# A decoder layer on eight cores: the shared expert's first up projection made per tile of 128 tokens, with residuals, maxima and values in another order

**Profiler page.** The page is one execution under the profiler, slowest core; times in us unless marked ns, Lnnn a source line. Parts: engine busy times, 40 slices in busy tenths (PEclk is TensorE's granted clock), DMA queues, the critical chain, the costliest instruction groups (busy, mean ns, idle before and its releaser), DMA issues.

```text
span 58.7 us, 1273 instructions; the slowest of 8 cores (58.0 to 58.7 us)
## 1 busy us (share of the span) xinstructions
PE 52.2 (89%) x450; PEld 42.4 (72%) x450; DVE 42.4 (72%) x119; ACT 28.0 (48%) x68; POOL 26.1 (44%) x40
## 2 busy tenths in 40 slices
PE   4998699899967999499999689999999999999930
PEld 1332587789956845288786159999999999999920
DVE  0955369999999699993976752499997966844850
ACT  0470342499994970899589754404214124043000
POOL 5607590078968004999850996970080000000000
PEclk9999999999999999999999999999999999999999
DMA  0689799989999810000000000000000000000002
GB/s 0 174 213 144 204 275 319 307 270 303 310 306 352 306 69 6 0 0 0 17 0 0 0 0 0 0 0 11 0 0 0 0 0 0 0 0 0 0 21 68
DMA packets 1896, 5.39 MB, mean 92 GB/s; under 512 B 355, under 2 KB 1123, under 8 KB 1763
## 3 DMA queue, kind: packets, MB, share of 16 engines
q1 hardware_dynamic: 1597, 5.05, 29.9%
q10 hardware_dynamic: 294, 0.28, 1.7%
HBM read 5.20 MB, written 0.13 MB: 91 GB/s over the span
## 4 chain that ended last, share of the span: by engine, by line
PE 62%; DVE 14%; DMA 9%; issue 6%; POOL 2%; ACT 2%; SPq 1%; DVEq 0%; ACTq 0%
PE banks L789 23%; PE banks L850 14%; DMA kv<-in_kv 9%; DVE banks L922 5%; PE banks L708 4%; PE banks L726 4%; DVE state L930 4%; PE banks L699 4%; PE banks L689 2%; PE banks L573 2%; PE banks L670 2%; PE banks L646 2%; PE banks L612 2%; POOL prod L395 1%; ACT probs L508 1%
## 5 line engine op out<-in xcount | busy, mean ns | idle before, releaser
L546 ACT ACTIVATE silu<-banks 128x512 f32<-128x512 f32 x9 | 5.4, 598 | 14.0 <-PE banks L789 14.0
L789 PE MATMUL banks<-x_hi,w_in_hi 128*128 128x256 f32 x36 | 10.9, 303 | 0.0
L789 PE MATMUL banks<-x_hi,w_in_lo 128*128 128x256 f32 x36 | 10.1, 281 | 0.0
L789 PE MATMUL banks<-x_lo,w_in_hi 128*128 128x256 f32 x36 | 10.0, 282 | 0.0
L1088 DVE TENSOR_TENSOR hid<-banks,silu 128x512 f32<-128x512 f32 (+1 forms) x10 | 6.3, 635 | 5.0 <-ACT silu L546 3.7
L850 PE MATMUL banks<-w,hid 128*128 128x128 f32 x72 | 9.4, 275 | 0.0
L389 POOL TENSOR_TENSOR w_in_lo<-w_in,w_in_hi 128x512 fp32r<-128x512 f32 x6 | 7.6, 1271 | 3.6 <-DVE weight L1134 3.2
L850 PEld LDWEIGHTS banks<-w,hid 128*128 128x128 f32 x72 | 8.8, 191 | 0.0
L789 PEld LDWEIGHTS banks<-x_hi,w_in_hi 128*128 128x128 f32 x36 | 6.8, 189 | 0.1
L789 PEld LDWEIGHTS banks<-x_hi,w_in_lo 128*128 128x128 f32 x36 | 6.8, 190 | 0.0
L789 PEld LDWEIGHTS banks<-x_lo,w_in_hi 128*128 128x128 f32 x36 | 6.7, 188 | 0.0
(11 more groups left out here) (138 smaller groups left out, 98.4 us busy)
## 6 DMA issues: line engine op xcount, KB each, us to landing
w_in<-in_w_in SPq DMA_DIRECT2D x3, 768.0 KB, 10.4
w<-in_w SPq DMA_DIRECT2D x1, 1152.0 KB, 14.4
outp<-in_outp SPq DMA_DIRECT2D x1, 704.0 KB, 6.9
kv<-in_kv SPq DMA_DIRECT2D x1, 256.0 KB, 5.4
cross<-in_cross SPq DMA_DIRECT2D x1, 224.0 KB, 7.1
wqkv<-in_wqkv ACTq DMA_DIRECT2D x1, 192.0 KB, 5.5
x<-in_x SPq DMA_DIRECT2D x1, 128.0 KB, 2.8
out<-x SPq DMA_DIRECT2D x2, 64.0 KB, 1.6
```

Source lines behind the costliest of these rows:

```text
L546: act.activation(silu[:, e % 2], h1_bank[e % 2].rearrange("q (f n) -> q f n", f=FCH), ACT.Silu).then_inc(silu_done, 1)
L789: return mm(dst[:, TOK * f:TOK * f + TOK], w[:, e, which, 128 * f:128 * f + 128], x_part[:, :], start=start, stop=stop, skip_group_check=True)
```

**Timings so far.**

| what | value |
|---|---|
| time, median of 3 runs | 60.99 us (60.6 to 65.02) |
| the profiled execution | 60.69 us, span 58.7 us on its slowest core |
| span of the 8 cores | 58.0 to 58.7 us |
| PE busy | 52.2 us (89%) |
| DVE busy | 42.4 us (72%) |
| ACT busy | 28.0 us (48%) |
| POOL busy | 26.1 us (44%) |
| share of the chain that ended last | PE 62%, DVE 14%, DMA 9%, issue 6% |

**Computes.**

```
x = x + linear_attention(layernorm(x))            # state = retention*state + gamma * v k^T, 16 heads of 8
x = x + cross_attention(layernorm(x), ctx, mask)  # rope on q and k, softmax(q k^T / sqrt(8), causal + mask) v, Wo, bo
x = x + ffn(layernorm(x))

# ffn, with D = 128, FF = 256, 8 routed experts, top 2, one shared expert
gates  = sigmoid(xf @ Wg);  vals, idx = top_k(gates, 2);  w = scatter(vals / sum(vals))
shared = silu(xf @ Ws1) * (xf @ Ws3) @ Ws2
h      = silu(xf @ We1[e]) * (xf @ We3[e])
out    = (shared + sum_e w_e * (h_e @ We2[e])) / 3
```

**Change tried.**

- The first up projection goes tile by tile: for each tile four products with the high part of x, two with the low part and the two gate products, 128 columns at a time instead of 256.
- The residuals of cross attention go into PSUM ahead of the scores, into columns of banks 1 and 5 that the scores don't use. The values have other columns of the same banks.
- PE subtracts the maxima of pieces 0 and 1 (before: 0, 3 and 4); DVE those of 2, 3 and 4 (before: 1 and 2).
- The values of pieces 0 and 1 are one call, those of 3 and 4 another.
- ACT makes the high weights of two experts ahead of `km` (before: of one, behind it), and the two small `poison` operations, which DVE made. POOL makes the low weights of expert 1 ahead of the scales of q instead of behind them.

```diff
-PE_SHIFTS = (0, 3, 4)
+PE_SHIFTS = (0, 1)
-HIGH_EARLY, HIGH_MIDDLE, HIGH_LATE = 1, 5, 7
-LOW_EARLY, LOW_MIDDLE, LOW_FOLDED, LOW_NORM, LOW_POOL = 1, 2, 3, 5, 6
+HIGH_EARLY, HIGH_MIDDLE, HIGH_LATE = 2, 5, 7
+LOW_EARLY, LOW_FOLDED, LOW_NORM, LOW_POOL = 2, 3, 5, 6
-        y_bank = [bank[1][:, 0:128], bank[5][:, 0:128]]
+        y_bank = [bank[1][:, 384:512], bank[5][:, 384:512]]
-        cross_bank = [bank[3][:, 0:D], bank[2][:, 0:D]]
+        cross_bank = [bank[1][:, 256:256 + D], bank[5][:, 256:256 + D]]
...
             act.activation(wg_hi, wg, ACT.Copy).then_inc(w_hi_ready, 1)
             high_weights(range(HIGH_EARLY))
+            act.wait_ge(k_rot, 1)
+            for h in range(SIDES * PAIRS):
+                act.activation(km[:, :, h, :], by_batch(k_rope[:, :]), ACT.Copy, scale=head_mask[:, h:h + 1]).then_inc(km_done, 1)
...
+            act.wait_ge(most_done, 1)
+            act.activation(poison[:, :], masked_most[:, :], ACT.Copy, scale=OVERFLOW).then_inc(poison_ready, 1)
+            act.wait_ge(poison_ready, 1)
+            act.activation(poison_eps[:, :], poison[:, :], ACT.Copy, scale=0.0, bias=EPS * HD).then_inc(poison_eps_ready, 1)
...
-            score(0, ((0, 1), (2, 3)))
+            cross_residual(0)
+            score(0)
 
             pe.wait_ge(q_rot, NT)
             for g in range(2):
                 score_bias_under(GROUPS + g)
+            cross_residual(1)
             pe.wait_ge(stat_done[1], NT)
             for g in range(2, GROUPS):
                 score_bias_under(GROUPS + g)
-            score(1, ((0, 1), (2, 3)))
+            score(1)
             shift(0)
+            shift(1)
             turn_probs(0)
             turn_probs(1)
-            shift(3)
-            shift(4)
-            pe.wait_ge(biased_done, NT)
-            cross_residual(0)
             turn_probs(2)
-            values(0)
-            values(1)
+            values((0, 1))
             turn_probs(3)
             turn_probs(4)
-            values(2)
+            values((2,))
             spread_inv(0)
-            values(3)
-            values(4)
-            cross_residual(1)
+            values((3, 4))
             spread_inv(1)
             cross_out(0)
...
             def first_hidden(dst):
 
-                pe.wait_ge(x_hi_done, NT)
-                for f in range(FCH):
-                    part(dst, 0, 0, f, w_in_hi, x_hi, f == 0, False)
-                    part(dst, 0, 0, f, w_in_lo, x_hi, False, False)
-                pe.wait_ge(x_lo_done, NT)
-                for f in range(FCH):
-                    m = part(dst, 0, 0, f, w_in_hi, x_lo, False, True)
+                for t in range(NT):
+                    pe.wait_ge(x_hi_done, t + 1)
+                    for f in range(FCH):
+                        at = slice(TOK * f + 128 * t, TOK * f + 128 * t + 128)
+                        column = slice(128 * f, 128 * f + 128)
+                        mm(dst[:, at], w_in_hi[:, 0, 0, column], x_hi[:, tile(t)], start=(t == 0 and f == 0), stop=False, skip_group_check=True)
+                        mm(dst[:, at], w_in_lo[:, 0, 0, column], x_hi[:, tile(t)], start=False, stop=False, skip_group_check=True)
+                    pe.wait_ge(x_lo_done, t + 1)
+                    for f in range(FCH):
+                        at = slice(TOK * f + 128 * t, TOK * f + 128 * t + 128)
+                        m = mm(dst[:, at], w_in_hi[:, 0, 0, 128 * f:128 * f + 128], x_lo[:, tile(t)], start=False, stop=True, skip_group_check=True)
+                    gates(t)
                 m.then_inc(h1_mm, 1)
...
             row_max(0)
+            row_max(1)
             norm_var(1, 1)
-            row_max(1)
+            row_max(2)
             scale_var(1)
-            shift(1)
-            row_max(2)
-            shift(2)
-            row_max(3)
-            row_max(4)
+            for n in DVE_SHIFTS:
+                if n > 2:
+                    row_max(n)
+                shift(n)
```

More of the change, by code:

```diff
@@ L196, in build @@
         scores = [halves[j][:, :, 0:PER_GROUP * SEQ].rearrange("q g (c m) -> q g c m", c=PER_GROUP) for j in range(NT)]
-        xn_bank = [[bank[0][:, 0:128], bank[5][:, 0:128]], None, [bank[4][:, 0:128], bank[5][:, 0:128]]]
+        xn_bank = [[bank[0][:, 0:128], bank[5][:, 0:128]], None, [bank[4][:, 0:128], bank[2][:, 0:128]]]
         v_bank = [bank[2][:, 0:128], bank[0][:, 128:256]]
@@ L405, in _ @@
                 pool.tensor_tensor(q_scale[:, t:t + 1], var_eps[1][:, t:t + 1], neg_half[:, :], ALU.pow).then_inc(rstd_done[1], 1)
-            low_weights(range(LOW_EARLY, LOW_MIDDLE))
             for n in range(FOLDED):
@@ L414, in _ @@
                 pool.tensor_tensor(fold_4[:, n], fold_2[:, n, :, :, 0:SEQ // 4], fold_2[:, n, :, :, SEQ // 4:SEQ // 2], ALU.add).then_inc(fold_done, 1)
-            pool.wait_ge(inv_widened, 1)
-            low_weights(range(LOW_MIDDLE, LOW_FOLDED))
+            pool.wait_ge(inv_widened, NT)
+            low_weights(range(LOW_EARLY, LOW_FOLDED))
             for t in range(NT):
@@ L475, in _ @@
                     act.activation(vblk[half, :, e, :, e, p, :], src[half, :, :, e, :], ACT.Copy).then_inc(vblk_done, 1)
-            act.wait_ge(k_rot, 1)
-            for h in range(SIDES * PAIRS):
-                act.activation(km[:, :, h, :], by_batch(k_rope[:, :]), ACT.Copy, scale=head_mask[:, h:h + 1]).then_inc(km_done, 1)
             def high_weights(experts):
@@ L515, in raw_values @@
             def raw_values(j):
-                act.wait_ge(av_mm, LAST_PIECE[j] + 1)
+                act.wait_ge(av_mm, (1, 3)[j])
                 act.activation(y_raw[:, tile(j)], y_bank[j], ACT.Copy).then_inc(y_raw_done, 1)
@@ L677, in _, with score @@
                 score_bias_under(g)
-            def score(j, pairs):
+            def score(j):
                 if j == 0:
@@ L682, in score @@
                 pe.wait_ge(q_rot, j + 1)
-                for pair in pairs:
+                for pair in ((0, 1), (2, 3)):
                     for b in range(PER_TILE):
@@ L717, in wait_copied, with values @@
                     pe.wait_ge(probsT_done, ACT_COPIES.index(n) + 1)
-            def values(n):
-                j, g0, g1 = PIECES[n]
-                wait_copied(n)
+            def values(pieces):
+                for n in pieces:
+                    wait_copied(n)
+                j, g0, g1 = PIECES[pieces[0]][0], PIECES[pieces[0]][1], PIECES[pieces[-1]][2]
                 for b in range(PER_TILE):
@@ L726, in values @@
                             m = mm(y_bank[j][32 * g:32 * g + 32, SEQ * b:SEQ * b + SEQ], vblk[:, at, e, g].rearrange("q e p d -> q (e p d)"),
-                                   probsT[:, j, g, e, SEQ * b:SEQ * b + SEQ], start=(e == 0 and b == 0), stop=(e == SIDES - 1), skip_group_check=True)
+                                   probsT[:, j, g, e, SEQ * b:SEQ * b + SEQ], start=False, stop=(e == SIDES - 1), skip_group_check=True)
                 m.then_inc(av_mm, 1)
@@ L738, in cross_residual @@
             def cross_residual(t):
[L740 to L743, removed]
+                pe.wait_ge(biased_done, t + 1)
+                mm(cross_bank[t], x1_biased[:, tile(t)], ident, start=False, stop=False, skip_group_check=True)
             def cross_out(t):
@@ L813, in _ @@
             turn_norm(2, 1)
-            gates(0)
             def up(e):
@@ L828, in up @@
                     first_hidden(h1_bank[0])
-                    gates(1)
                 else:
@@ L963, in _ @@
             dve.tensor_reduce(masked_most[:, :], bias_bank, AX.X, ALU.max).then_inc(most_done, 1)
[L964 to L967, removed]
             for t in range(NT):
```

**Effect.** Run time went up by 0.74%.

| | before | after |
|---|---|---|
| time, median of 15 runs each, on the same chip | 60.79 us | 61.21 us |
| ratio | 1 | 1.0074 [1.0048, 1.0100] |
| profiled execution | 60.69 us | 61.37 us |
| its longest span | 58.7 us | 58.1 us |
| time of an execution less its longest span, median (range) | 2.0 us (1.7 to 2.1), 64 executions of all comparisons | 2.9 us (2.0 to 3.3), 12 executions |

The kernel became slower by 0.7 % (0.42 us by the medians), although the records of its work became shorter. Ratios, longest spans and the last row leave out the slow executions, in which cores of one half of the chip ran at a lower clock or which took over 1.5 % more than the kernel's fastest. The spans of before were kept only in the later comparisons, where before took 60.93 to 61.05 us with a longest span of 59.1 us.

What follows compares the result with a forecast made beforehand. The prediction took the chain between 20 and 36 us to lie almost all on PE. A 0.39 us loss at the first up projection less 0.25 us gained in attention gave about +0.1 us: 61.1 us, between 60.2 and 62.2.

Steps and rivals of the forecast that it cites:

- Attention: forecast a gain of 0.25 us: Cross attention: the division of tile 1 starts at about 31.0 us instead of 31.26, a gain of 0.25 us.
- the sum: Whole kernel: +0.39 us at the first up projection less 0.25 us in attention, about +0.1 us, no change.
- The residual between the last values and the last inverse: End of attention on PE: it costs 0.42 us on the chain and leaves that place.
- hold the division of tile 1: ACT in attention: two high weights, 1.16 us long, precede copying tile 1's values, so division starts at about 31.0 us.
- The second subtraction: PE before the second exponential: subtracting the second piece behind the first costs 1.12 us; ACT's exponentials come some 0.6 us later.
- the limit that the forecast named: End of attention: ACT gets through its high weights at about 30.7 us; PE's last inverse was estimated at 30.75.
- First up projection: forecast a loss of 0.39 us: Last turn to next projection: sixteen products at 0.12 us take 1.92 us instead of 1.53, a loss of 0.39 us.
- the weight load as the floor: First up projection on PE: weight loads keep products 0.12 us apart, so half the columns save no time.
- The strongest way to slower: First up projection: 128-column float32r products at plain float32 rate, about 0.22 us each, add 1.2 us; slower had chance 0.17.
- the two conditions for faster: PE the only limit in attention and half-width products in half the time: together about 59.9 us; faster had chance 0.08.

**Why the forecast had the right size of time for the wrong reasons.**

**The main cause.** The change shortened the work and lengthened what comes behind it. From the last products of linear attention to the end of the last addition (the stretch) the kernel took 39.21 us before and 38.71 us after, on every core. But the time of an execution exceeds its longest span by 2.9 us now (median of 12 executions) and did so by 2.0 us before (64 executions, 1.7 to 2.1). -0.50 + 0.9 gives +0.4 us (about +0.3 with the longest spans, 58.2 us against an estimated 58.8, in place of the stretch); measured were +0.42 us (61.21 against 60.79, ratio 1.0074 [1.0048, 1.0100]).

In that tail four of the eight cores fetch a packet of 16 KB of instructions, 0.9 to 1.4 us long, some 2 us behind their last record, and the time follows the last of these packets: the profiled executions of the changed kernel, of one that streams the columns twice and of one with three more zero products took 61.37, 61.87 and 61.08 us, and in each the last packet ended 0.31 us past that time (61.68, 62.18 and 61.39 us from its core's first instruction). The cost goes with the program that PE has to fetch and not with what the new products do on the array. With three zero products added to the changed kernel and six products of another stage left out (447 PE matrix instructions, against 459 with the zero products alone) the per-tile projection was still there, the stretch was still 38.71 us, no core fetched the packet, the one before it came at 41.4 to 45.3 us instead of 39.3 to 40.1, the excess was 1.7 us instead of 2.8, and the ratio to before fell from 1.0036 to 0.9892. In all kernels with 450 instructions or fewer no core fetched it behind its last record.

The Trainium skill says on its page "Advanced Engine Details and Errata", section "ISA Cache", that a line holds 16 KB, 256 instructions; the packets agree in size. The Trainium skill's page "Runtime: NRT & Kernel Launch", section "Instruction fetch mechanics", says that crossing a 16 KiB boundary costs one bump of the DMA tail, mostly hidden; here the fetch stands behind the last record, where the rows show no work to hide it, and the measured excess of 0.9 us decides.

**What stays open.** No record shows the wait itself. That the execution waits for the packet rests on the ends that agree and on the excess coming and going with the packet; why the packet's end lies 0.31 us past the time isn't known. Where one core alone fetched it, another core could set the time: the packet ended 0.05 us past the time in one kernel and 0.84 us short of it in the other. The number of instructions doesn't settle when a core fetches it. Six small products put into the middle of the kernel with the attention half alone gave it the 456 instructions of the changed kernel, but the packet on one core and an excess of 2.1 us; the same six at the end of the kernel before gave 1.8 us and a ratio of 1.0014. Why four cores fetch it in one program and one or none in another wasn't found. Nor was why the excess is 1.7 to 1.8 us instead of 2.0 in five of the variants, those with only the attention half among them.

**Attention: forecast a gain of 0.25 us, measured 0.71 us.** That a residual leaves the tail and gives time back was right. The term was mis-sized in three steps.

- The merged values had no price in the sum. Put back into a call per piece, in the kernel with the attention half alone, they made the stretch 38.99 instead of 38.50 us: 0.49 us. The rows show where: the 32 products of tile 0 took 0.58 us merged and 0.83 us apart, the last step of tile 1 0.57 and 0.82. A call for one piece of tile 0 writes two of the four groups of 32 output rows, the merged one all four in turn; in the last step of tile 1 the pieces have one group each, and the merged call alternates between two. The Trainium skill, "TensorE: Matmul & The Clock Gate", section "Part 3: Packing small matmuls", says that products at different tile positions run concurrently in the array; the trace agrees, with 18 ns for each of the 32 instead of 26.
- The residual between the last values and the last inverse was counted at its 0.42 us. Its leaving gave 0.23 us: before, residual and inverse took 0.42 and 0.24 us behind the last values, after, the inverse alone takes 0.43. What comes first behind the values takes 0.42 or 0.43 us in either kernel.
- ScalarE was forecast to hold the division of tile 1 until about 31.0 us, by its two high weights. It didn't. They start at 28.85 us in the timeline of the changed kernel, and the copy of tile 1's values follows at 29.94, while PE is at its last products:

```profile
28.85 1.16 ACT L477 ACTIVATE w_in_hi<-w_in 128x512 fp32r<-128x512 f32 x2
29.94 0.28 ACT L517 ACTIVATE y_raw<-banks 128x128 f32<-128x128 f32 x1
```

The division starts at 30.35 us, right behind PE. The second subtraction had been counted as another 1.12 us, which made the exponentials late; PE made both in one run of 1.95 us, and in exchange it no longer subtracts two later pieces (0.94 us before). From the last products of linear attention to the first ones with the values both kernels take the same all in all, 9.87 and 9.88 us. What is left of the gain without the merged values, 0.71 - 0.49 = 0.22 us, is near the 0.25 that was forecast, and that is luck: it is what the residual's leaving gave, and not the limit that the forecast named. What the new orders on ScalarE, VectorE and GpSimd gave or cost by themselves wasn't tested.

**First up projection: forecast a loss of 0.39 us, measured 0.22 us.** The forecast put sixteen products, twelve of 128 columns and four for the gates, at 0.12 us each where PE had taken 1.53 us, with the weight load as the floor. That half the columns save almost nothing held. In the changed kernel narrow products follow each other at 0.11 us, where those with 256 columns stood 0.125 us apart (2.25 us for 18). Streaming the columns twice through the twelve narrow products lengthened the stretch by only 0.1 us, and a gate product with 8 columns takes 0.11 us too. That the weight load sets this distance fits these figures, but no run changed the load alone. The size was off by taking 0.12 us for all sixteen; they took 1.75 us, 0.11 each. The strongest way to slower, narrow float32r products at 0.22 us each as in plain float32, didn't come: they take half of that. (Its 62.3 us lay just outside the stated range.) Of the two conditions for faster, PE as the only limit in attention came true, half-width products in half the time didn't.

**The sum: forecast +0.1 us, measured +0.42 us.** By the measured sizes of its own two parts it should have been -0.5 us. The step that failed is the one that wasn't written: that what the records lose or gain reaches the time in full. That holds up to the last record only; a term of +0.9 us behind it was missing. The forecast time was near by luck: two errors, a gain too small by 0.46 us and a loss too large by 0.17, together offset most of that term.

**The clock as a rival.** With the per-tile projection alone the kernel lost 1.9 % [1.4, 2.4], and in its profiled execution one core's granted clock fell from 1.00 to 0.53 behind the narrow products, which cost that core 1.5 us. That explains a part of the loss in that kernel, where the longest span grew by 1.0 us and the median core by 0.3. It isn't the cause in the full change: there seven cores of the profiled execution ran at 1.0 and one at 0.996, and neither twice the columns (1.0048) nor fuller gaps (1.0036) removed more than 0.23 us.

**What to carry to other kernels.**

Read the time of the profiled execution less its longest span beside the span, before and after: a change that shortens the chain can still lose behind the last record, and this kernel lost 0.9 us there after winning 0.5 in the work. On PE, small products that go to different groups of output rows should stand next to each other in the program, even where that makes one of them wait for a later copy; here that was worth 0.49 us, most of the gain in attention. Splitting a product by columns to start earlier pays only if the wait that it removes is longer than the added products take: here it made six more products, 0.22 us in all, and no wait ended sooner for it.

**What the runs showed of the hardware that was not expected.**

- A packet of 16 KB on the instruction queue, behind the last record of a core, with the time over the longest span going from 2.0 to 2.9 us. In three kernels the last such packet ended 0.31 us past the time of the execution. With 444 to 450 PE matrix instructions it appeared on no core, with 456 to 459 on none to four.
- The same packet beside the output's store: on one core of the kernel with six products added at the end, and on one with the per-tile projection alone, it came ahead of the end, and SP issued the two stores in 1.45 and 1.56 us instead of 0.82.
- float32r products of 128 columns stand 0.11 us apart and those of 256 columns 0.125 us.
- Two starts of the same stage on different cores lie over 1 us apart (16.77 to 17.94 us in one execution), while the work from there on has the same length on all eight within 0.02 us.
